# One-hots moved within the turn of a graph network's edge stage, and five of sixteen query loads issued by ScalarE

**Profiler page.** One profiled execution on the slowest core, in us unless ns is written; L12 is line 12 of the kernel. 1 busy time (PEld: TensorE's weight loads), 2 busy tenths in 40 slices (PEclk: granted clock), 3 DMA queues, 4 the chain that ended last, 5 costly groups with the idle time before them and its releaser, 6 DMA issues.

```text
span 2840.7 us, 44201 instructions
## 1 busy us (share of the span) xinstructions
PE 1913.0 (67%) x9046; PEld 1540.5 (54%) x9046; DVE 1673.1 (59%) x3881; ACT 985.8 (35%) x1627; POOL 1851.9 (65%) x1910
## 2 busy tenths in 40 slices
PE   0762377777677777767477477777767777777565
PEld 0430366666556666656344366666656666666453
DVE  5322466666666666666455466666666666666364
ACT  0332134333333343333255333433333333433231
POOL 5666677776767677775434677777767676767242
PEclk9986666666776666676689666766676666666655
DMA  5863788777877787786244688877888777877310
GB/s 116 231 157 117 202 240 241 233 231 225 239 222 232 227 235 223 231 237 184 60 169 197 197 245 237 236 233 223 232 226 234 216 231 220 234 223 220 100 27 13
DMA packets 635347, 567.87 MB, mean 200 GB/s; under 512 B 105589, under 2 KB 561981, under 8 KB 628806
## 3 DMA queue, kind: packets, MB, share of 16 engines
q0 software_dynamic: 92896, 268.20, 32.2%
q1 hardware_dynamic: 328568, 184.41, 23.0%
q10 hardware_dynamic: 213690, 113.42, 13.8%
HBM read 391.49 MB, written 190.83 MB: 205 GB/s over the span
## 4 chain that ended last, share of the span: by engine, by line
SPq 29%; PE 27%; issue 17%; DVE 10%; ACT 6%; DMA 4%; POOL 4%; ACTq 2%; DVEq 0%; POOLq 0%
SPq L596 12%; SPq L597 12%; PE ps L1005 10%; PE ps L959 6%; PE ps L860 2%; DVE big L1612 2%; ACT small L1200 2%; ACT small L1203 2%; SPq L604 2%; ACT small L1233 1%; PE ps L840 1%; ACTq L1238 1%; DMA small<-row_table 1%; SPq L582 1%; PE ps L990 1%
## 5 line engine op out<-in xcount | busy, mean ns | idle before, releaser
L723 POOL DMA_INDIRECT big<-line_table,slot_idx x1568 | 1513.7, 965 | 599.5 <-issue 453.6
L959 PE MATMUL ps<-big,small 128*128 128x128 f32 x3136 | 718.1, 401 | 476.4 <-ACT small L1203 373.3
L959 PEld LDWEIGHTS ps<-big,small 128*128 128x128 f32 x3136 | 612.2, 291 | 520.0 <-issue 481.4
L1005 PE MATMUL ps<-big 128*128 128x136 f32 x3136 | 635.5, 380 | 102.1 <-DVE big L1658 51.1
L1005 PEld LDWEIGHTS ps<-big 128*128 128x128 f32 x3136 | 586.3, 278 | 170.2 <-issue 155.6
L1612 DVE TENSOR_TENSOR big<-big,ps 128x512 f32<-128x512 f32 x392 | 265.8, 678 | 427.7 <-PE ps L959 417.6
L1603 DVE TENSOR_TENSOR big<-iota_row,cols 128x512 f32<-128x512 f32 x392 | 270.2, 693 | 279.7 <-PE ps L1005 275.0
L1233 ACT ACTIVATE small<-ps 128x408 f32<-128x408 f32 x588 | 265.3, 472 | 347.6 <-PE ps L1005 342.9
L1614 DVE TENSOR_REDUCE small<-big 128x32 f32<-128x512 f32 x392 | 268.9, 686 | 13.5
L1200 ACT ACTIVATE small<-small,part_minus 128x1024 f32<-128x1024 bf16 x196 | 224.9, 1147 | 133.1 <-DMA small<-rel_rows 59.0
L1658 DVE TENSOR_TENSOR big<-big,ps 128x512 f32<-128x512 f32 x392 | 242.2, 680 | 2.9 <-ACT small L1215 2.9
(11 more groups left out here) (237 smaller groups left out, 1812.2 us busy)
## 6 DMA issues: line engine op xcount, KB each, us to landing
big<-q_table SPq DMA_DIRECT2D x1568, 64.0 KB
row_table<-small ACTq DMA_DIRECT2D x196, 408.0 KB
small<-rel_rows SPq DMA_DIRECT2D x98, 512.0 KB
row_table<-small ACTq DMA_DIRECT2D x98, 272.0 KB
big<-line_table,slot_idx POOLq DMA_INDIRECT x1568
small<-reset_rows SPq DMA_DIRECT2D x196, 64.0 KB
small<-row_table SPq DMA_DIRECT2D x196, 8.5 KB
x_slots<-big SPq DMA_DIRECT2D x1, 2064.0 KB, 19.6
```

The source lines that it names most:

```text
L723: pool.indirect_dma_start(out=lines[:, e.b, t, :], out_offset=None, in_=line_table, in_offset=bass.IndirectOffsetOnAxis(ap=slot_idx[e.b][: ...
L959: mm = pe.matmul(bank(j % 2, P, t % QT * P, (t % QT + 1) * P), spread[:, t, :], window[e.u][:, t, :], start=True, stop=True)
L1005: mm = pe.matmul(bank(2 + (UNITS * e.r + unit) % BANKS, P, at, at + SUMS), hot[e.u][:, t, :], lines[:, e.b, t, AT_SUMS:LINE], start=True, ...
```

**Old kernel.**

| what | value |
| --- | --- |
| median of three runs (lowest to highest) | 2839.84 us (2833.41 to 2843.14) |
| the profiled execution: its time, its span | 2842.57 us, 2840.7 us |
| busy PE, DVE, ACT, POOL | 1913.0, 1673.1, 985.8, 1851.9 us |
| mean granted PE clock | 0.69 of full speed |
| HBM traffic over the span | 205 GB/s |

**Reference program.**

```python
for l in range(2):
    k, q, v = (typed_linear(x, ntype, W[l]) for W in (Wk, Wq, Wv))     # (nodes, 8, 16)
    a  = (rel_apply(k[src], etype, Watt[l]) * q[dst]).sum(-1) * pri[l][:, etype].T / 4
    ex = exp(a - segment_max(a, dst)[dst])
    alpha = ex / (segment_sum(ex, dst)[dst] + 1e-16)
    m  = rel_apply(v[src], etype, Wmsg[l])
    agg = segment_sum(alpha[..., None] * m, dst)
    out = silu(typed_linear(agg, ntype, Wa[l]))
    al  = sigmoid(skip[l][ntype])[:, None]
    x = layernorm(out * al + x * (1 - al)) * g[l] + b[l]
result = layernorm(x_in + x @ Wff + bff)
```

**Change tried.** ACT's transposed one-hots are split in halves. In a turn ACT now issues five of the windows of group g, makes half 0 for g, does the exponential and the copies of group g - 2 (before: g - 1), makes half 1 for g, and then stores the sums of g - 2. ACT thus makes the one-hots of a group while PE is in the turn before that group's. SP issues eleven windows, and its loads are reordered: ranks and slot indices of group g, windows and resets of g - 1, ends of g - 4. DVE's one-hots `hot` move from the start to the end of its turn. PE and POOL are as they were.

```diff
+SP_WINDOWS = 11
@@ SP
+            def windows_loaded(l, e, first):
+                G = l * GROUPS + e.g
+                if not first:
                     sp.wait_ge(s_rq, START + CHUNKS * (G - 1))
+                    sp.sem_inc(s_loads, 1)
+                for t in range(SP_WINDOWS):
                     base = sp.value_load(bases[0:1, ds(e.g * GT + t, 1)])
                     sp.dma_start(window[e.u][:, t, :], q_table[ds(base, P), :]).then_inc(s_win_in[e.u], 16)
...
+            def edge_loads(l, g, i):
+                e, d = group(g, i), group(g - 1, i)
+                ranks_loaded(l, e, False)
+                slots_loaded(l, e, False)
+                windows_loaded(l, d, g == 1)
...
+                if g >= 4:
+                    ends_loaded(l, group(g - 4, i))
+                if g > 1:
+                    resets_loaded(l, d, False)
@@ ACT
+            def onehots_transposed(l, e, h):
                 G = l * GROUPS + e.g
                 act.wait_ge(s_rel_in[e.u], 16 * (l * uses2(e.u) + e.uses2 + 1))
+                half = slice(h * GT // 2, (h + 1) * GT // 2)
+                act.wait_ge(s_stc, START + 2 * G + h)
+                act.activation(apart, rel_row[e.u][:, half, :], ACT.Square, bias=part_minus[:, 0:1]).then_inc(s_apart, 1)
+                act.wait_ge(s_apart, 2 * G + h + 1)
+                act.wait_ge(s_rq, START + CHUNKS * (G - 1) + 2 * h + 2)
+                act.activation(spread[:, half, :], apart, ACT.Relu, bias=1.0, scale=-1.0).then_inc(s_stc, 1)
+
+            def windows_loaded(l, e, first):
+                G = l * GROUPS + e.g
+                if not first:
+                    act.wait_ge(s_rq, START + CHUNKS * (G - 1))
+                    act.sem_inc(s_act_loads, 1)
+                for t in range(SP_WINDOWS, GT):
+                    base = act.value_load(bases[0:1, ds(e.g * GT + t, 1)])
+                    act.dma_start(window[e.u][:, t, :], q_table[ds(base, P), :]).then_inc(s_win_in[e.u], 16)
...
                 def turn(g, i):
-                    e, d = group(g, i), group(g - 1, i)
-                    onehots_transposed(l, e)
-                    exponentials(l, d)
-                    probabilities_copied(l, d)
+                    e, d = group(g, i), group(g - 2, i)
+                    windows_loaded(l, e, g == 1)
+                    onehots_transposed(l, e, 0)
                     if g >= 2:
-                        firsts_stored(l, group(g - 2, i))
-                    sums_stored(l, d)
+                        exponentials(l, d)
+                        probabilities_copied(l, d)
+                    onehots_transposed(l, e, 1)
+                    if g >= 3:
+                        firsts_stored(l, group(g - 3, i))
+                    if g >= 2:
+                        sums_stored(l, d)
@@ DVE
                 def turn(g, i):
                     e, d = group(g, i), group(g - 1, i)
-                    onehots(l, e, False)
                     tile_ends(l, d)
...
                     weighted(l, d)
                     scored(l, e, 3)
+                    onehots(l, e, False)
```

More of the change, by code:

```diff
@@ L412, in build @@
         s_loads = sem("load_turns")
+        s_act_loads = sem("act_load_turns")
         s_idx_in = [sem(f"slot_indices_in{b}") for b in range(3)]
@@ L583, in ends_loaded, with ranks_loaded @@
                                  rows[ds(c.g, 1), :, k * (P - 1), :].rearrange("o t c -> (o t) c")).then_inc(s_ends_in[c.u], 16)
-            def edge_loads(l, e, c, first):
+            def ranks_loaded(l, e, first):
                 G = l * GROUPS + e.g
@@ L590, in edge_loads, with slots_loaded, resets_loaded @@
                 sp.dma_start(rel_row[e.u].rearrange("p t e -> p (t e)"), relative.partition_broadcast(P)).then_inc(s_rel_in[e.u], 16)
+            def slots_loaded(l, e, first):
                 if not first:
-                    sp.wait_ge(s_prod, START + CHUNKS * (G - 2))
+                    sp.wait_ge(s_prod, START + CHUNKS * (l * GROUPS + e.g - 2))
+                    sp.sem_inc(s_loads, 1)
+                sp.dma_start(slot_idx[e.b][:, :], codes[:, ds(e.g * GT, GT)]).then_inc(s_idx_in[e.b], 16)
+            def windows_loaded(l, e, first):
+                G = l * GROUPS + e.g
+                if not first:
                     sp.wait_ge(s_rq, START + CHUNKS * (G - 1))
-                sp.dma_start(slot_idx[e.b][:, :], codes[:, ds(e.g * GT, GT)]).then_inc(s_idx_in[e.b], 16)
-                for t in range(GT):
+                    sp.sem_inc(s_loads, 1)
+                for t in range(SP_WINDOWS):
                     base = sp.value_load(bases[0:1, ds(e.g * GT + t, 1)])
                     sp.dma_start(window[e.u][:, t, :], q_table[ds(base, P), :]).then_inc(s_win_in[e.u], 16)
-                if c is not None:
-                    ends_loaded(l, c)
+            def resets_loaded(l, e, first):
                 if not first:
-                    sp.wait_ge(s_diff, START + G - 1)
+                    sp.wait_ge(s_diff, START + l * GROUPS + e.g - 1)
                     sp.sem_inc(s_loads, 1)
@@ L605, in edge_loads, with later_weights @@
                                  .unsqueeze(1).broadcast_to([GT, HEADS, P])).then_inc(s_reset_in[e.u], 16)
+            def later_weights(l):
+                if l > 0:
+                    output_weights(l)
+                if l + 1 < LAYERS:
+                    weights_of_nodes(sp, l + 1)
+            def edge_loads(l, g, i):
[3 more added lines that the diff above has]
+                windows_loaded(l, d, g == 1)
+                if g == 1:
+                    resets_loaded(l, d, True)
+                    later_weights(l)
+                if g >= 4:
+                    ends_loaded(l, group(g - 4, i))
+                if g > 1:
+                    resets_loaded(l, d, False)
             for l in range(LAYERS):
@@ L612, in _ @@
                     sp.wait_ge(s_t_out[j], 16 * NBATCH * (l + 1))
[L613 to L618, removed]
+                slots_loaded(l, group(0), True)
+                ranks_loaded(l, group(0), True)
+                turns(sp, lambda g, i: edge_loads(l, g, i))
+                windows_loaded(l, group(GROUPS - 1), False)
+                ends_loaded(l, group(GROUPS - 4))
+                resets_loaded(l, group(GROUPS - 1), False)
                 for g in range(GROUPS - 3, GROUPS):
@@ L1192, in skips_weighted @@
                 act.activation(skip_sig[:, :], skip_sig[:, :], ACT.Sigmoid).then_inc(s_skip, 1)
-            def onehots_transposed(l, e):
+            def onehots_transposed(l, e, h):
                 G = l * GROUPS + e.g
                 act.wait_ge(s_rel_in[e.u], 16 * (l * uses2(e.u) + e.uses2 + 1))
[L1197 to L1203, removed]
+                half = slice(h * GT // 2, (h + 1) * GT // 2)
[12 more added lines that the diff above has]
+                    act.dma_start(window[e.u][:, t, :], q_table[ds(base, P), :]).then_inc(s_win_in[e.u], 16)
             def exponentials(l, e):
@@ L1242, in turn @@
                 def turn(g, i):
-                    e, d = group(g, i), group(g - 1, i)
-                    onehots_transposed(l, e)
-                    exponentials(l, d)
-                    probabilities_copied(l, d)
+                    e, d = group(g, i), group(g - 2, i)
+                    windows_loaded(l, e, g == 1)
+                    onehots_transposed(l, e, 0)
                     if g >= 2:
-                        firsts_stored(l, group(g - 2, i))
-                    sums_stored(l, d)
-                skips_weighted(l)
-                onehots_transposed(l, group(0))
-                turns(act, turn)
[L1254 to L1259, removed]
+                        exponentials(l, d)
[5 more added lines that the diff above has]
+                        sums_stored(l, d)
+                skips_weighted(l)
+                if l == 0:
+                    act.wait_ge(s_bases, 1)
+                act.wait_ge(s_q_out, 16 * TILES_N * (l + 1))
+                windows_loaded(l, group(0), True)
+                onehots_transposed(l, group(0), 0)
+                onehots_transposed(l, group(0), 1)
+                turns(act, turn)
+                for g in range(GROUPS - 2, GROUPS):
+                    exponentials(l, group(g))
+                    probabilities_copied(l, group(g))
+                    firsts_stored(l, group(g - 1))
+                    sums_stored(l, group(g))
+                firsts_stored(l, group(GROUPS - 1))
             first_nodes_stage()
```

**Outcome.** Faster: a run takes 4.2% less time than it did.

The kernel after takes 2721.71 us (median of four runs, 2713.94 to 2726.9) against 2840.56 us before: ratio 0.9577, 95% interval 0.9557 to 0.9597. That is 118.9 us less. In the profiled executions (115.6 us apart) the two edge stages, each from its first gather to its last, fell from 2099.3 to 2000.6 us together, which is 98.7 us, or 1.0 us for each of the 98 turns; the rest of the span fell from 741.4 to 724.5 us. The prediction was 2740 us, with 2700 to 2795 as its range.

A forecast was written before the change was run, and what follows sets the result against it. The prediction took TensorE's wait for ScalarE's one-hots as the limit, with GpSimd's gathers next. That bounded the gain at 1.3 us a turn, 124 us over 98 turns; it took 100 us, giving 2740 us, range 2700 to 2795.

The forecast's parts named there:

- The ring: Edge stages, TensorE's sums through ScalarE back to TensorE: should fall from about 21 to 17 us a turn.
- the one-hots' wait bounded the old kernel: Edge stages: TensorE waits for ScalarE's transposed one-hots, 162.4 us in 900, about 4 us a turn, which the change removes.
- VectorE's one-hots were 0.7 us in the way: VectorE's turn: its own one-hots stand ahead of the scans; moving them clears about 0.7 us.
- the five loads and half 0 end before VectorE's chain does: ScalarE's turn: loads add perhaps 5 us of issue, before a VectorE chain that ends later anyway.
- GpSimd comes next, at 20.2 us a turn: GpSimd's 16 gathers a turn, 1.264 us each by busy plus issue, limit the gain after the ring falls.
- The size: Both edge stages: at most 1.3 us a turn, 124 us over 98 turns, of which 100 us is taken.
- The way to the other side: Loads and half 0 delay the exponential beyond the 4 us saved; 0.5 us a turn worse, 2889 us; chance 0.07.

**Why the prediction held, and which of its steps did not.**

The main cause of the 118.9 us is that two limits of nearly equal length were taken away together. Before, SyncE needed about 21.4 us a turn to issue its loads (15.7 to 16.6 for the sixteen windows, the rest for six other loads and the gaps). The ring, that is the chain of work from TensorE's sums through ScalarE back to TensorE's next sums, needed about 21.0 us (16 gathers to a turn, 900 us / 685 gathers, with SyncE relieved and the one-hots left in place), 4 of them with TensorE waiting for the transposed one-hots. Either alone holds the turn. The 21.0 us have ScalarE's five loads in them, which made TensorE wait about 0.4 us a turn longer for the exponential, so the ring before may have been shorter by that. The two parts measured one by one show it (the last two columns are of the profiled executions: both stages from first to last gather, and the rest of the span):

| ScalarE's one-hots, SyncE's order | window loads of SyncE / ScalarE | time | against before | stages | rest |
| --- | --- | --- | --- | --- | --- |
| old | 16 / 0 | 2840 to 2843 us | | 2099 us | 741 us |
| old | 11 / 5 | 2823 us | -20 us | 2075 us | 743 us |
| new | 16 / 0 | 2840 us | 0 | 2113 us | 725 us |
| new | 11 / 5 | 2722 us | -119 us | 2001 us | 725 us |

About 99 us of the gain are in the turns: the five loads alone gave 24 of them, the new order alone none, and the rest needs both. The other 17 are in the time outside the turns and come with the new order, whoever issues the loads.

- **That the one-hots' wait bounded the old kernel: half right.** The prediction read TensorE's 162.4 us of waiting for ScalarE's Relu, 4 us a turn, as the limit. With the one-hots moved and all sixteen loads left on SyncE, the kernel took 2839.61 us, ratio 0.9992: the wait went, and came back as TensorE waiting on the row table's ends, 177.4 us in 900, because SyncE loads these behind its windows. The step that failed is this one: SyncE's queue, a limit beside the ring, has no term in the prediction. The five loads, written down only as a cost for ScalarE, are a part without which no turn became shorter. The rows were there: in the kernel before, SyncE's queue held 29% of the chain that ended last, and in its timeline one set of loads followed the other with gaps of 0.2 to 0.6 us.
- **That VectorE's one-hots were 0.7 us in the way: no effect in the new kernel.** With these alone put back at the start of the turn it took 2723.85 us against 2721.71.
- **That the five loads and half 0 end before VectorE's chain does: wrong.** The prediction took the loads for about 5 us, and they are 5.1. But they start only behind the last evacuation and store; in the turn looked at, ScalarE read the first load's base 1.9 us after VectorE had begun the scans that lead to the exponential, and Square and Relu stand behind the loads. The exponential began 3.95 us after its input was ready, and TensorE waited for it 5.5 us a turn, against 0.7 before. The ring therefore fell only to GpSimd's length, about 20.3 us a turn, and not to 17.
- **That GpSimd comes next, at 20.2 us a turn: right in size, not the only one.** GpSimd ran at 1.271 us a gather, 20.3 us a turn, with 8.0 us of waits left in 900. But with a quarter of the gathers taken out the kernel still took 2727.84 us: the ring through ScalarE, loads included, is equally long. Without ScalarE's loads it took 2696.07 us, with the chain of waits on the gathers; without both 2480.57 us, at 18.1 us a turn. So the ring is at most 18.1 us without the loads; the 17 that the prediction gave it with the loads in it were not reached.
- **The size.** The prediction took 100 us from the turns, of a bound of 124, and nothing elsewhere. The turns gave 99, and 17 came outside them, for which the sum has no term: between the stages (249.0 to 237.6 us from the last gather of the first to the first of the second) and behind the last gather (211.9 to 207.1). The bound was sound, since it came from the durations of an engine's own instructions and not from another engine's waits. But that the bound was nearly reached was in part luck. The change happened to relieve SyncE's queue, whose limit the prediction had not seen, and the ring, forecast at 17 us, ended at GpSimd's 20.3; by estimate, half a microsecond a turn more would have taken 49 us of the gain (0.5 times 98 turns).
- **The way to the other side** was a late exponential. It happened, by 3.95 us in the turn looked at, but the ring had given up as much at the start of the turn, and GpSimd would have held the turn at 20.3 us in any case: with ScalarE's loads left out the exponential came in time (TensorE's wait for it fell to 1.1 us a turn, 46.6 us in 44 turns), and the kernel gained 26 us more and no more.
- **What no term names: TensorE's own pace.** Its query multiplies fell from 403 to 324 ns in the mean, 2.5 us a turn, as more of them ran at a granted clock of 1.00 in place of 0.50. By itself this does not set the time: with the one-hots moved and all sixteen loads on SyncE they took 306 ns, and the kernel 2839.61 us. What it is worth within the ring no run shows.

On moving loads to another queue, the Trainium skill, page "Perfetto Trace Analysis", section "DMA Optimizations", says that balancing across the engines that can issue may help where generating descriptors is the bottleneck. The measurements agree with the "may": five of sixteen loads moved gave 20 us alone, and made the difference of 118 us once the other limit was away.

When one part was undone in another way, with both pairs of ScalarE's one-hots back behind the evacuations and SyncE in its new order, the kernel took 3443.91 us. SyncE then issued the row table's ends behind a wait for the late Relu, and TensorE stood 7 us a turn for them. SyncE's queue, working in order, passed one late wait on to all that stood behind it.

What was not tried: ScalarE's five loads placed behind the exponential; and, in the old order, SyncE relieved of five loads with nobody else issuing them, which would give the length of the ring alone.

**What to carry to other kernels.**

Where a turn is 21 us, list every engine and every DMA-issuing queue whose own work comes near it, before a wait is called the limit: here SyncE's queue and the ring with the one-hots were at 21.4 and 21.0 us, and behind them GpSimd and the ring with the loads at 20.2 and 20.3. Taking one of a pair away gave between nothing and 26 us, taking both 119 and 241. A forecast from the next engine's own instruction times is a bound that can hold even if the story of the present limit is incomplete, but to reach it all of the present limits must go. DMA issue put in an engine's instruction stream delays what stands behind it: at the head of ScalarE's turn the five loads made the exponential 4 us late. Put into the 4 us in which ScalarE waited for VectorE anyway, in the old order, they made TensorE's wait for it 0.4 us longer.

**What the runs showed of the hardware.**

A window load costs its queue about 0.9 to 1.0 us: reading the base from SBUF takes 0.27 us (median of 1568 in the kernel before, at most 1.59), the load's issue 0.33 to 0.36, the rest are register steps and gaps; ScalarE issues them at about SyncE's pace (4.24 us for five against 10.70 for eleven, the first read left out in both).

GpSimd's gathers take 0.95 us to issue (median 0.946, at most 1.48). Of the 75 in the kernel after that took over 1.05 us, 69 overlap VectorE's comparison of two SBUF operands, though most of the 236 that overlap it did not lengthen so. In the timeline of the kernel after:

```profile
1709.17 2.53 DVE L1650 TENSOR_TENSOR big<-iota_row,cols 128x512 f32<-128x512 f32 x4
1709.25 1.42 POOL L753 DMA_INDIRECT big<-line_table,slot_idx  x1 [0.30 <-issue]
1710.97 0.95 POOL L753 DMA_INDIRECT big<-line_table,slot_idx  x1 [0.30 <-issue]
```

The Trainium skill, page "SBUF — State Buffer", section "Who interferes with whom", has VectorE instructions with two SBUF inputs contend with GpSimd instructions that read SBUF. The trace agrees for the first gather, which lengthens by 0.47 us; the next ran at 0.95 us though VectorE's comparison went on until 1711.70, so the cost is less than the overlap. No run here took the comparison away.
